# A pair of experts as three tiles of 128 rows, and four buffers for their results

**Profiler page.** The page is one execution under the profiler, slowest core; times in us unless marked ns, Lnnn a source line. Parts: engine busy times, 40 slices in busy tenths (PEclk is TensorE's granted clock), DMA queues, the critical chain, the costliest instruction groups (busy, mean ns, idle before and its releaser), DMA issues.

```text
span 478.5 us, 7411 instructions
## 1 busy us (share of the span) xinstructions
PE 364.6 (76%) x2385; PEld 318.2 (66%) x2385; DVE 297.1 (62%) x1050; ACT 173.3 (36%) x370; POOL 254.5 (53%) x277
## 2 busy tenths in 40 slices
PE   6869999999999994413597787979779779798200
PEld 4556899999899893303586676968668669686100
DVE  2678487987698697142364555555455456454894
ACT  1675552312212210202354454535444545354100
POOL 3536621325884884777355655656456456565500
PEclk9996999999999999555699978879797988797655
DMA  8999996001121210225477646657576567687552
GB/s 301 404 418 417 334 423 280 1 1 47 68 69 36 79 69 23 103 103 164 115 211 211 201 127 196 210 168 203 158 216 182 145 202 210 176 292 268 204 175 89
DMA packets 32587, 87.34 MB, mean 183 GB/s; under 512 B 6757, under 2 KB 8015, under 8 KB 28960
## 3 DMA queue, kind: packets, MB, share of 16 engines
q1 hardware_dynamic: 23104, 69.58, 43.1%
q0 software_dynamic: 9216, 17.10, 10.9%
q10 hardware_dynamic: 224, 0.14, 0.1%
HBM read 47.24 MB, written 43.73 MB: 190 GB/s over the span
## 4 chain that ended last, share of the span: by engine, by line
PE 57%; DVE 14%; issue 10%; another core or an unknown queue 7%; ACT 5%; POOL 5%; DMA 1%; DVEq 0%; POOLq 0%; ACTq 0%
PE bank L860 13%; PE bank L716 7%; PE bank L831 6%; PE bank L850 5%; DVE x L1534 5%; PE bank L848 4%; PE bank L849 4%; PE bank L702 4%; PE bank L704 4%; PE bank L703 4%; POOL slots_in L513 2%; PE bank L645 2%; ACT w_hi L1073 1%; DVE w_dn L1465 1%
## 5 line engine op out<-in xcount | busy, mean ns | idle before, releaser
L606 POOL DMA_INDIRECT levels_out<-w_gu,z_row x128 | 125.4, 979 | 95.4 <-ACT w_gu L1066 62.6
L860 PE MATMUL bank<-ring,w_dn 96*96 96x256 f32 x256 | 81.9, 450 | 26.8 <-DVE w_dn L1465 26.8
L848 PE MATMUL bank<-w_hi 128*96 128x192 f32 x256 | 73.2, 286 | 14.1 <-DVE w_hi L1434 4.8
L513 POOL DMA_INDIRECT slots_in<-rows,slot x64 | 65.3, 1021 | 19.6 <-issue 15.8
L702 PE MATMUL bank<-gath_r,w_hi 128*128 128x256 f32 (+1 forms) x224 | 72.7, 325 | 0.0
L860 PEld LDWEIGHTS bank<-ring,w_dn 96*96 96x96 f32 x256 | 43.8, 193 | 39.4 <-DVE w_dn L1465 29.3
L850 PE MATMUL bank<-w_hi 128*96 128x192 f32 x256 | 69.3, 271 | 0.0
L849 PE MATMUL bank<-w_hi 128*96 128x192 f32 x256 | 69.3, 271 | 0.0
L1434 DVE TENSOR_TENSOR w_hi<-bank,w_hi 128x384 fp32r<-128x384 f32 x64 | 35.5, 555 | 52.3 <-ACT w_hi L1073 31.0
L704 PE MATMUL bank<-gath_r,w_gu_r 128*128 128x256 f32 (+1 forms) x224 | 64.8, 289 | 0.0
L703 PE MATMUL bank<-xn_r,w_hi 128*128 128x256 f32 (+1 forms) x224 | 64.6, 288 | 0.0
(11 more groups left out here) (193 smaller groups left out, 663.0 us busy)
## 6 DMA issues: line engine op xcount, KB each, us to landing
slots_in<-zeros SPq DMA_DIRECT2D x12, 1060.0 KB, 22.9
w_gu<-slots_in SPq DMA_DIRECT2D x32, 397.5 KB
ring<-in_gate_up_dram SPq DMA_DIRECT2D x32, 384.0 KB
levels_out<-zeros SPq DMA_DIRECT2D x8, 1024.0 KB, 21.2
ring<-in_down_dram SPq DMA_DIRECT2D x32, 192.0 KB
levels_out<-w_gu,z_row POOLq DMA_INDIRECT x128
w_dn<-in_down_dram SPq DMA_DIRECT2D x1, 1792.0 KB, 10.1
w_gu<-in_gate_up_dram SPq DMA_DIRECT2D x1, 1792.0 KB, 16.2
```

The source lines that it names most:

```text
L513: pool.indirect_dma_start(xs_dram, bass.IndirectOffsetOnAxis(ap=slot[:, j, k:k + 1], axis=0), rows3[:, j, :], None, bounds_check=E1 * CAP - 1,
L606: pool.indirect_dma_start(z_dram, bass.IndirectOffsetOnAxis(ap=z_row[:, a, n, h:h + 1], axis=0), ys_sb[:, a % 2, n, h, :], None, bounds_ch ...
L848: pe.matmul(o, high, xsT_hi[:, n, k, :], start=(k == 0), stop=False)
L860: ins = pe.matmul(bank[2 + n][0:SH, h * H:(h + 1) * H], hid1[:, n, h * SH:(h + 1) * SH], wd_sb[:, a, n, :], start=True, stop=True)
```

**Old kernel.**

| what | value |
|---|---|
| time, median of 3 runs | 482.37 us (480.62 to 482.72) |
| the profiled execution: time, span | 480.27 us, 478.5 us |
| busy in the span: TensorE, its weight load, VectorE, ScalarE, GpSimd | 76%, 66%, 62%, 36%, 53% |
| granted TensorE clock, mean | 0.853 of full speed |
| line 606, indirect stores of results | 128, 125.4 us busy |
| line 860, down products | 256 records, 81.9 us busy |
| line 1066, copies of results | 64, 37.2 us busy |

**Computes.**

```python
logits = x.astype(jnp.float32) @ gate_weight.astype(jnp.float32).T      # 64 experts
scores = jax.nn.softmax(logits, axis=-1)
topk_w, topk_idx = jax.lax.top_k(scores, K)                             # K = 8
topk_w = topk_w / jnp.sum(topk_w, axis=-1, keepdims=True)
...
g = jax.lax.ragged_dot(sorted_tokens, w_gate, group_sizes)              # 256 -> 96
u = jax.lax.ragged_dot(sorted_tokens, w_up, group_sizes)                # 256 -> 96
out = jax.lax.ragged_dot(jax.nn.silu(g) * u, w_down, group_sizes)       # 96 -> 256
...
y = jnp.sum(outs * topk_w[:, :, None], axis=1)
```

**Patch.** A pair becomes three tiles of 128 rows: the first 128 slots of each expert, and a shared tile with the last 64 slots of both. Rows come in by three loads in place of one, and each tile is turned whole, the shared one once for each expert. The down products of an expert are one of 128 rows and one of 64; the two of 64 rows are made one behind the other for the pair, and write to the lower and the upper half of a bank's partitions. Results are copied and stored by tiles, three copies and three stores for a pair in place of two and four. There are four result buffers, each with its own semaphore, and four buffers for hidden values in place of two.

```diff
+REST = CAP - P
+XS_LOADS = 16 * 3
+Z_PAIR = 16 * 3
...
-        XS = RING * 4 * HX
-        xs_sb = flat_gu[0:SH, 0:XS].rearrange("p (a n s h) -> p a n s h", a=RING, n=2, s=2)
-        ys_sb = flat_gu[0:SH, XS:XS + 8 * H].rearrange("p (a n s h) -> p a n s h", a=2, n=2, s=2)
+        XS = RING * 3 * HX
+        xs_sb = flat_gu[:, 0:XS].rearrange("p (a s h) -> p a s h", a=RING, s=3)
+        ys_sb = flat_gu[:, XS:XS + 3 * RING * H].rearrange("p (a s h) -> p a s h", a=RING, s=3)
...
+        def turned_rows(n):
+
+            return bank[6 + n][:, :].rearrange("p (k s) -> p k s", k=KH)[:, :, n * REST:n * REST + CAP]
...
+        rest_bank = [bank[4], bank[5]]
...
             def load_rows(p, a):
-                dma(xs_sb[:, a, :, :, :].rearrange("p n s h -> p n (s h)"), one(xs_pair, p), ld_xs[a])
+                dma(xs_sb[:, a, 0:2, :], one(xs_pair[:, 0:P, :, :], p), ld_xs[a])
+                for n in range(2):
+                    dma(xs_sb[n * REST:(n + 1) * REST, a, 2:3, :], one(xs_pair[:, P:CAP, n:n + 1, :], p), ld_xs[a])
...
-                for n in range(2):
-                    until(ys_ready, r * E1 + i * UN + 2 * a + n + 1, again)
-                    for h in range(2):
-                        pool.indirect_dma_start(z_dram, bass.IndirectOffsetOnAxis(ap=z_row[:, a, n, h:h + 1], axis=0),
-                                                ys_sb[:, a % 2, n, h, :], None, bounds_check=K1 * B * N - 1,
-                                                oob_is_err=False).then_inc(st_z[a % 2], 16)
+                for n in range(3):
+                    if n < 2:
+                        until(ys_ready, r * E1 + i * UN + 2 * a + n + 1, again)
+                    else:
+                        until(rest_ready, r * PAIRS + i * RING + a + 1, again)
+                    pool.indirect_dma_start(z_dram, bass.IndirectOffsetOnAxis(ap=z_row[:, a, n:n + 1], axis=0),
+                                            ys_sb[:, a, n, :], None, bounds_check=K1 * B * N - 1,
+                                            oob_is_err=False).then_inc(st_z[a], 16)
...
                 for k in range(KH):
-                    for h in range(2):
-                        ins = pe.transpose(bank[6 + n][:, k * CAP + h * SH:k * CAP + (h + 1) * SH],
-                                           xs_sb[:, a, n, h, 0:H].rearrange("p (q k) -> p k q", k=KH)[:, k, :],
-                                           ident[0:SH, 0:SH])
+
+                    for h, tile in enumerate(((0, 2), (2, 1))[n]):
+                        c = (2 * k + h) * P
+                        ins = pe.transpose(bank[6 + n][:, c:c + P],
+                                           xs_sb[:, a, tile, 0:H].rearrange("p (q k) -> p k q", k=KH)[:, k, :],
+                                           ident[:, :])
...
-                for h in range(2):
-                    ins = pe.matmul(bank[2 + n][0:SH, h * H:(h + 1) * H], hid1[:, n, h * SH:(h + 1) * SH],
-                                    wd_sb[:, a, n, :], start=True, stop=True)
+                ins = pe.matmul(bank[2 + n][:, 0:H], hid1[:, u % 4, n * REST:n * REST + P], wd_sb[:, a, n, :],
+                                start=True, stop=True)
+                if n == 1:
+                    if not (isinstance(r, int) and isinstance(i, int) and i * RING + u // 2 < 2):
+
+                        pe.wait_ge(rest_ready, r * PAIRS + i * RING + u // 2 - 1)
+                    for m in range(2):
+                        at = (1 - m) * P
+                        ins = pe.matmul(rest_bank[u // 2 % 2][m * REST:(m + 1) * REST, 0:H],
+                                        hid1[:, (u - 1 + m) % 4, at:at + REST], wd_sb[:, a, m, :], start=True, stop=True)
                 ins.then_inc(y1_done, 1)
...
-                a, n = u // 2 % 2, u % 2
-                if n == 0 and not (isinstance(i, int) and isinstance(r, int) and i == 0 and u < 4):
-
-                    act.wait_ge(st_z[a], (r * (PAIRS // 2) + i * (RING // 2) + u // 4) * 64)
+                a, n = u // 2 % RING, u % 2
+                if n == 0 and not (isinstance(i, int) and isinstance(r, int) and i == 0):
+
+                    act.wait_ge(st_z[a], (r * (PAIRS // RING) + i) * Z_PAIR)
                 act.wait_ge(y1_done, r * E1 + i * UN + u + 1)
-                act.copy(ys_sb[:, a, n, :, :].rearrange("p s h -> p (s h)"), bank[2 + n][0:SH, :])\
-                   .then_inc(ys_ready, 1)
+                act.copy(ys_sb[:, a, n, :], bank[2 + n][:, 0:H]).then_inc(ys_ready, 1)
+                if n == 1:
+                    act.copy(ys_sb[:, a, 2, :], rest_bank[a % 2][:, 0:H]).then_inc(rest_ready, 1)
...
             def rows_high(r, i, u):
...
-                act.copy(xsT_hi[:, n, :, :].rearrange("p k s -> p (k s)"), bank[6 + n][:, 0:KH * CAP])\
-                   .then_inc(xsT_high, 1)
+                act.copy(xsT_hi[:, n, :, :], turned_rows(n)).then_inc(xsT_high, 1)
```

More of the change, by code:

```diff
@@ L39 @@
 CAP = 192
-SH = CAP // 2
+REST = CAP - P
+XS_LOADS = 16 * 3
+Z_PAIR = 16 * 3
 MORE = -(-(B * N) // CAP)
@@ L185, in build @@
         flat_gu = w_gu[:, :, :, :, :].rearrange("p c k g f -> p (c k g f)")
-        XS = RING * 4 * HX
-        xs_sb = flat_gu[0:SH, 0:XS].rearrange("p (a n s h) -> p a n s h", a=RING, n=2, s=2)
-        ys_sb = flat_gu[0:SH, XS:XS + 8 * H].rearrange("p (a n s h) -> p a n s h", a=2, n=2, s=2)
-        below = sb("below", [SH, 2, 2, K1])
-        level = sb("level", [SH, 2, 2])
-        z_row = sb("z_row", [SH, RING, 2, 2], I32)
+        XS = RING * 3 * HX
+        xs_sb = flat_gu[:, 0:XS].rearrange("p (a s h) -> p a s h", a=RING, s=3)
+        ys_sb = flat_gu[:, XS:XS + 3 * RING * H].rearrange("p (a s h) -> p a s h", a=RING, s=3)
+        pair_exp = sb("pair_exp", [P, PAIRS, 3])
+        below = sb("below", [P, 3, K1])
+        level = sb("level", [P, 3])
+        z_row = sb("z_row", [P, RING, 3], I32)
         stage = sb("stage", [P, 1, HX])
@@ L194, in build @@
         silu1 = flat_dn[0:F1, 4 * CAP:6 * CAP].rearrange("p (n s) -> p n s", n=2)
-        hid1 = flat_dn[0:F1, 6 * CAP:8 * CAP].rearrange("p (n s) -> p n s", n=2)
+        hid1 = flat_dn[0:F1, 6 * CAP:10 * CAP].rearrange("p (n s) -> p n s", n=4)
+        def turned_rows(n):
+            return bank[6 + n][:, :].rearrange("p (k s) -> p k s", k=KH)[:, :, n * REST:n * REST + CAP]
         rank_all = sb("rank_all", [P, TILES, K1])
@@ L213, in build @@
         level_row = sb("level_row", [1, K1], I32)
-        stores = sb("stores", [1, 2, K1], I32)
+        stores = sb("stores", [1, RING, K1], I32)
         slf_all = sb("slf_all", [P, TILES, K1])
@@ L322, in build @@
         ld_xs = [sem(f"ld_xs_{i}") for i in range(RING)]
-        st_z = [sem(f"st_z_{i}") for i in range(2)]
+        st_z = [sem(f"st_z_{i}") for i in range(RING)]
         z_row_ready = sem("z_row_ready")
@@ L336, in build @@
         ys_ready = sem("ys_ready")
+        rest_ready = sem("rest_ready")
         wexp_in = sem("wexp_in")
@@ L393, in _ @@
                 dma(z_level[a], zeros[:, 0:TILES * H], zero_fill_out)
-            xs_pair = xs_dram.rearrange("(p n q s) h -> p q n (s h)", n=2, q=SH, s=2)
+            xs_pair = xs_dram.rearrange("(p n q) h -> p q n h", n=2, q=CAP)
             out_tile = out.rearrange("b (t p) h -> (b t) p h", p=P)
@@ L430, in load_levels @@
             def load_levels():
-                sp.wait_ge(stores_ready, 2)
+                sp.wait_ge(stores_ready, 1)
                 for lv in range(K1):
-                    need = [sp.value_load(stores[0:1, n, K1 - 1 - lv:K1 - lv], min_val=64, max_val=64 * (PAIRS // 2))
-                            for n in range(2)]
-                    for n in range(2):
+                    need = [sp.value_load(stores[0:1, n, K1 - 1 - lv:K1 - lv], min_val=Z_PAIR, max_val=Z_PAIR * (PAIRS // RING))
+                            for n in range(RING)]
+                    for n in range(RING):
                         sp.wait_ge(st_z[n], need[n])
@@ L443, in load_levels_again @@
             def load_levels_again(r):
-                for n in range(2):
-                    sp.wait_ge(st_z[n], (r + 1) * 64 * (PAIRS // 2))
+                for n in range(RING):
+                    sp.wait_ge(st_z[n], (r + 1) * Z_PAIR * (PAIRS // RING))
                 for lv in range(K1):
@@ L548, in _ @@
                               channel_multiplier=TILES, allow_small_or_imprecise_dtypes=True).then_inc(places_ready, 1)
+                    pool.iota(pair_exp[:, :, 0:2], pattern=[[2, PAIRS], [1, 2]], base=0, channel_multiplier=0,
+                              allow_small_or_imprecise_dtypes=True).then_inc(places_ready, 1)
+                    pool.wait_ge(places_ready, 2)
+                    for n in range(2):
+                        pool.iota(pair_exp[n * REST:(n + 1) * REST, :, 2], pattern=[[2, PAIRS]], base=n,
+                                  channel_multiplier=0, allow_small_or_imprecise_dtypes=True).then_inc(places_ready, 1)
+                    pool.wait_ge(places_ready, 4)
                 for c in range(NCH):
```

(22 more changed lines are left out.)

**Predicted.** No engine was taken to limit the expert stage; ScalarE's halts for result buffers did. A pair's 6.80 us, about 4.8 without halts, was put at 6.0 with remaining delays, saving 26 us: 456 us, between 436 and 488.

**Effect.** Faster: a run takes 7.4% less time than it did.

The changed kernel takes 445.05 us (median of 10 runs), the kernel before 480.46 us beside it: a ratio of 0.9258 (95% interval 0.9215 to 0.930). The profiled spans are 443.6 and 478.5 us, and the expert stage holds all of the difference: from the first to the last of the 64 gate activations it lasts 174.5 us (233.5 to 408.0) where it lasted 210.3 us (232.9 to 443.2). Divided by 63 steps and doubled, that is 5.54 us for a pair of experts, and 6.68 us before.

What follows compares the result with a forecast made beforehand.

Steps and rivals of the forecast that it cites:

- the halts as waits for a result buffer: Expert stage, ScalarE: stores hold up two result buffers, about 11 halts of 6.1 us, 65 us in all; four buffers relieve it.
- The slow stretch behind a halt: Expert stage: slow work after ScalarE's 3.84 us halt, products taking 2.02 us, counted within the 6.1 us lost per halt.
- GpSimd's stores as a side term: Expert stage: three stores in place of four, at 0.98 us and 0.3 us issue each; GpSimd falls from 5.1 to 3.9 us.
- Wider turns: Expert stage, TensorE: turns grow from 96 to 128 columns, costing an estimated 0.15 us for an expert.
- the products side by side: Expert stage, TensorE: the side-by-side down products give back 0.43 us for a pair if they really overlap, otherwise nothing.
- The split row loads: Expert stage: rows arrive in three loads with pieces half as long, costing transfer time that the prediction could not size.
- the slower ending: Expert stage: halts belong to all transfers and stay; turns add 5 us, split loads some 4, giving 491 us; slower chance 0.23.
- The sum: Expert stage: a pair goes from 6.80 to 6.0 us; 32 times 0.8 is 26 us, giving 456 us.
- The tail: The combination after the expert stage: its tail was expected to stay unchanged.

**Why the prediction was right in its number and wrong in its reason.**

The prediction was 456 us for a measured 445.05 us (before: 480.46 us), and the cause it gave was not the cause. So the nearness of the number is luck: the sum took nearly all of its gain from halts that four buffers would end, and four buffers alone gave nothing.

**The main cause of the gain** is that a pair of experts issues three indirect stores from GpSimd in place of four. Leaving one of the four stores out of the kernel before, with nothing else changed, took it to 431.03 us (ratio 0.8938) and the stage from 6.68 to 5.09 us for a pair; adding a store of 64 rows to the changed kernel took it to 500.5 us (ratio 1.038) and from 5.54 to 7.05 us. So a store costs the stage about 1.5 to 1.6 us. With four stores that moved no rows the kernel before kept its time (480.22 us, ratio 0.9936), so it is the store as such that costs, not the bytes it moves. The Trainium skill says in "DMA: Bandwidth & Descriptors", section "SWDGE vs HWDGE vs iDMA", that a transfer issued from GpSimd has its descriptors computed by software there before the engines move anything; the run without rows agrees with a cost on that side (8.35 MB less moved, 0.6% less time), but as its queue still had all 9216 packets, it doesn't show that the cost lies there.

**The step that failed: the halts as waits for a result buffer.** The prediction read ScalarE's halts of 3.84 us, every 20.39 us, as the wait for the stores of an earlier pair to free one of two buffers, and counted on four buffers to end them. Four buffers alone left the kernel before at 483.53 us (ratio 1.0015) with the same halts, 3.8 us long and 20.3 us apart; the three tiles with two buffers had the whole gain (445.14 us, 0.9249). The kernel's program already speaks against the reading. The instruction that halts is the gate activation of line 1057, and its wait is for TensorE's gate and up products; the wait for a buffer stands behind it, ahead of the copy of line 1066. Around the halt that ends at 357.40 us (start, length, engine, line, operation):

```profile
355.34 0.25 PE L850 MATMUL bank<-w_hi 128*96 128x192 f32 x1
...
357.63 0.57 ACT L1066 COPY w_gu<-bank 96x512 f32<-96x512 f32 x1
```

By its record the last gate and up product ends at 355.59 us, 1.81 us before the activation starts, and the copy then follows without a wait of its own. Over the stage (250 to 445 us) ScalarE's waits for an unnamed signal are 19.2 us at the gate activation and 1.5 us at the copy. That the halt ended 1.5 us after a store's end was read correctly from the timeline, and it spoke for the stores as such; it didn't say that ScalarE waited for a buffer.

**The slow stretch behind a halt.** The prediction booked 6.1 us for each halt as time lost, the slow products behind it (2.02 us in place of 0.86) among them. With four more products for each expert the kernel before ran its stage at a granted clock of 0.94 to 1.00 from 260 to 440 us, where it had 0.77 to 0.89, and took 483.94 us all the same (ratio 1.0021): a fuller clock alone gave nothing. That the full clock of the changed kernel follows from its shorter waits is likely, but argued and not shown.

**GpSimd's stores as a side term.** The prediction had the right term, four stores becoming three, but sized a store at 0.98 us and 0.3 us of issue, 5.1 to 3.9 us for a pair, and gave it no time of its own in the sum. Measured, a store is worth 1.5 to 1.6 us of a pair's time.

**Turns and products.** Wider turns were booked with 0.15 us for an expert, as 128 columns in place of 96. In the quick stretches an expert's four take 0.47 us whole where they took 0.44, so the term is 0.03 us; turned whole, the kernel before took 480.81 us (ratio 0.9937). For the products side by side the prediction had 0.43 us for a pair or nothing. In the changed kernel's chain their four records take 0.58 us, where four of the full product take 0.90, but the turns behind them take 0.67 us and not 0.47: 0.12 us is left. The Trainium skill says in "TensorEngine Tiling (Array Packing)", section "Key Properties", that changing the tiling mode drains TensorE; the 0.20 us on the turn behind agrees with it.

**The loads.** The split row loads, which the prediction could not size, were not measured alone; in the pages the packets of all loads took 43.1% of 478.5 us before and 46.8% of 443.6 us after, 206 and 208 us for the same 69.58 MB, so the shorter pieces cost the transfer engines little. With weight loads of 72 KB for a pair in place of 576 KB the changed kernel took 444.3 us and the one before 484.84 us, with halts of 3.8 us as ever, a single run each. That speaks against the slower ending that was put forward, halts that belong to the transfers as a whole, as far as the weight loads go. Its 491 us were also summed wrongly: the turns stood in it with 5 us, where 0.15 us for each of 64 experts is 9.6 us, and no row gave its 4 us for the split loads.

**The sum.** 6.0 us for a pair were expected, 5.54 us came: a pair came out quicker than booked. Three stores of 96 rows gave 5.09 us and three of 128 rows with all else of the change 5.54 us. What of these 0.45 us is the larger stores, and what the row loads and the rest of the tiles, was not separated. The tail was rightly left alone: the eight levels of the combination run at 3.3 us each before and after.

**What stays open** is the way in which a store holds up the others. Most of its records are 0.92 us long in the kernel before, 0.30 us of issue lie between two, GpSimd is idle for much of the stage, and no run shows what makes 1.5 us of that, nor how a store could hold up a signal between other engines.

**What to carry to other kernels.**

Count the instructions of an engine whose records are rough, and take one away to see what it is worth: an idle share on GpSimd did not mean that its stores were hidden. Fill the 128 rows of an indirect store: here a store of 64 rows cost the stage as much as one of 96 (1.5 and 1.6 us). Before a halt is put down to a buffer, look up which instruction halts and what it waits for in the program, and change the number of buffers alone; before a low clock is put down as lost time, add work and see whether the time moves.

**What the runs showed of the hardware that was not expected.**

TensorE's records, whose ends are modelled, can end well ahead of what waits for them. The changed kernel's timeline (start, length, engine, line, operation, [idle before, releaser]):

```profile
282.60 0.65 PE L892 MATMUL bank<-ring,w_dn 96*64 96x256 f32 x4
...
282.84 0.97 POOL L629 DMA_INDIRECT levels_out<-w_gu,z_row  x1 [0.31 <-issue]
...
284.70 1.53 SPq L383 DMA_DIRECT2D w_gu<-slots_in  x3
284.71 0.37 ACT L1098 COPY w_gu<-bank 128x256 f32<-128x256 f32 x1 [1.14 <-PE bank L892]
...
288.15 0.65 PE L892 MATMUL bank<-ring,w_dn 96*64 96x256 f32 x4
...
288.41 0.97 POOL L629 DMA_INDIRECT levels_out<-w_gu,z_row  x1 [0.30 <-issue]
...
290.26 0.90 SPq L383 DMA_DIRECT2D w_gu<-slots_in  x2
290.27 0.37 ACT L1098 COPY w_gu<-bank 128x256 f32<-128x256 f32 x1 [1.09 <-PE bank L892]
```

SyncE's loads and ScalarE's copy wait for the same signal of the side-by-side products. The products' records end at 283.25 and 288.80 us, both followers start together 1.46 us later, and both times that is 0.89 us after the end of GpSimd's last store. Two followers at once speak for a late signal, or for products that end later than their records, and not for a busy follower. The halts of the kernel before look alike: the gate activation at 357.40 us started 1.81 us after the record of the last product it waits for, and 1.54 us after the end of GpSimd's last store. What ties this to the store is not shown.

The clock fell after idling, as one halt of the kernel before shows by the microsecond (start and end, length, busy time of TensorE, its weight load, VectorE, ScalarE and GpSimd, then granted clock, transfer share, GB/s):

```profile
356.00:357.00 1.00, 0.00 (x0) 0.00 (x0) 0.00 (x0) 0.00 (x0) 0.00 (x0) 1.00 0.79 248
357.00:358.00 1.00, 0.00 (x0) 0.00 (x0) 0.17 (x1) 0.60 (x2) 0.00 (x0) 0.94 0.05 16
358.00:359.00 1.00, 0.77 (x2) 0.63 (x3) 0.56 (x2) 1.00 (x4) 0.00 (x0) 0.50 0.00 0
...
364.00:365.00 1.00, 1.00 (x8) 0.80 (x7) 0.00 (x0) 0.39 (x1) 0.00 (x0) 0.65 1.00 353
```

TensorE has no record from 355.6 to 358.2 us, the granted clock goes from full (2.4 GHz) to half (1.2 GHz) at the end of that, at about 357.9 us, and is full again at about 364.7 us, with TensorE at work from 358.2 us on. In the kernel before with four more products for each expert, where TensorE had 0.72 us more work for a pair, it hardly fell (0.94 to 1.00).
